# Row maxima turned in fp32 in two groups of eight heads and split afterwards, with x1's scaling on ScalarE and fewer router steps

### What does this kernel compute?

```python
attn = jnp.einsum('bhqd,bhkd->bhqk', q, k) * scaling      # q, k after rope
probs = jax.nn.softmax(attn, axis=-1)
out = jnp.einsum('bhqk,bhkd->bhqd', probs, v)             # v = x @ v_w.T + v_b
x = _layernorm(x + out @ out_w.T + out_b)
...
p = jax.nn.sigmoid(x @ gate_w.T)
p = p / jnp.sum(p, axis=-1, keepdims=True)
w, idx = jax.lax.top_k(p, TOPK)                           # 16 experts, TOPK = 2
w = w / jnp.sum(w, axis=-1, keepdims=True)
inter = jax.nn.silu(gate) * up                            # gate, up = x @ gate_up_proj[e]
y = jnp.einsum('eti,eih->eth', inter, down_proj)
x = _layernorm(x + combine of y by w)
```

### What does the change do?

The maxima stay in fp32. ScalarE writes each group of eight heads twice side by side, TensorE transposes the 16 columns in fp32, ScalarE copies the result as bf16 (`max_hi`), and one VectorE operation makes the bf16 rows from `max_hi` and the fp32 result: the rounded maximum in the first eight rows and the remainder in the other eight. There are two groups in place of four; `mt0` stands at the end of step 4 and `mt1` at the end of step 0 of the next iteration. The first scores pair that needs `mt0` is at step 6, and the first that needs `mt1` at step 2. x1's scaling (by `rstd`, with `shift` = -mean*rstd from GpSimd), the eviction of V and the copy of the first expert's number are on ScalarE. V's bias is multiplied by the output weights once and added to the output bias. The router ranks by -(1 + exp(-logit)).

```diff
 UNITS = [
-    (0, "qk0", 0), (0, "lg", 5), (0, "mt3", 3),
+    (0, "qk0", 0), (0, "lg", 5), (0, "mt1", 3),
     (1, "tr0", 4), (1, "tr1", 4), (1, "pv0", 3),
-    (2, "at", 4), (2, "pv1", 3), (2, "mt0", 2), (2, "ps", 6),
+    (2, "at", 4), (2, "pv1", 3), (2, "ps", 6),
     (3, "tp0", 1), (3, "op", 4),
-    (4, "tp1", 1), (4, "qk1", 0), (4, "tp2", 1),
-    (5, "mt1", 2), (5, "vv", 2), (5, "pv2", 3),
-    (6, "mt2", 2), (6, "pv3", 3),
-    (7, "xt", 4),
+    (4, "tp1", 1), (4, "qk1", 0), (4, "tp2", 1), (4, "mt0", 2),
+    (5, "pv2", 3),
+    (6, "vv", 2),
+    (7, "pv3", 3), (7, "xt", 4),
 ]
 NAMES = [u[1] for u in UNITS]
 LAG = {u[1]: u[2] for u in UNITS}
 BANK = {name: n % 2 for n, name in enumerate(NAMES)}
 MAXLAG = 6
 ITERATIONS = B + MAXLAG
-ROUTE_STEPS = 11
+ROUTE_STEPS = 6
 ...
-        negmax = sb("negmax", [P, ST, H])
-        mplanes = sb("mplanes", [P, 4, ST, 2, 4], BF16)
-        mT = sb("mT", [8, 4, S], BF16)
+        negmax = sb("negmax", [P, ST, 2, 8])
+        max_twice = sb("max_twice", [P, ST, 2, 16])
+        max_hi = sb("max_hi", [16, 2, S], BF16)
+        mT = sb("mT", [16, 2, S], BF16)
 ...
                     pool.tensor_scalar(vareps[:], moments[:, :, 1], 1.0, EPS, ALU.mult, ALU.add).then_inc(s_ve, 1)
-                    pool.wait_ge(s_ve, b + 1)
+                    if b >= 1:
+                        pool.wait_ge(s_x1, ST * b)
+                    pool.tensor_scalar(shift[:], moments[:, :, 0], -1.0, 0.0, ALU.mult, ALU.add).then_inc(s_ve, 1)
+                    pool.wait_ge(s_ve, 2 * b + 2)
                     pool.tensor_tensor(rstd[:], vareps[:], half_neg[:, 0:ST], ALU.pow).then_inc(s_rstd, 1)
+                    pool.wait_ge(s_rstd, b + 1)
+                    pool.tensor_tensor(shift[:], shift[:], rstd[:], ALU.mult).then_inc(s_shift, 1)
 ...
+            def normalise(b):
+                act.wait_ge(s_shift, b + 1)
+                for t in range(ST):
+                    nc.scalar.activation(x1[:, ST * b + t, 0:D], y[:, t, :], ACT.Identity, scale=rstd[:, t:t + 1],
+                                         bias=shift[:, t:t + 1]).then_inc(s_x1, 1)
+
+            def maxima_twice(b, g):
+                act.wait_ge(s_red, 16 * b + 8 * g + 8)
+                nc.scalar.copy(max_twice[:, :, g].rearrange("p t (l h) -> p t l h", l=2),
+                               negmax[:, :, g].unsqueeze(2).to_broadcast([P, ST, 2, 8])).then_inc(s_twice, 1)
+
+            def first_expert(b):
+                act.wait_ge(s_route, ROUTE_STEPS * b + 5)
+                nc.scalar.copy(x1[:, ST * b:ST * b + ST, D + 1], best_i[:, :, 0]).then_inc(s_first, 1)
 ...
+                    if step == 0 and runs(i, 3):
+                        maxima_twice(i - 3, 1)
+                    if step == 4 and runs(i, 2):
+                        maxima_twice(i - 2, 0)
 ...
-                            empty(i, name, mT[:, g, :], unit(name, BF16)[0:8, 0:S])
+                            is_filled(act, i, name)
+                            nc.scalar.copy(max_hi[:, g, :], unit(name)[0:16, 0:S]).then_inc(s_mhi, 1)
 
                             was_emptied(act, i, name)
-                            act.dma_start(stacks[QROWS:SROWS, (u + ulag) % 2, 0, g // 2, 4 * (g % 2):4 * (g % 2) + 4, :],
+                            act.dma_start(stacks[QROWS:SROWS, (u + ulag) % 2, 0, g],
                                           mT[:, g, :]).then_inc(s_mrows[g], 16)
+                        elif name == "vv":
+                            if i - ulag >= 2:
+                                act.wait_ge(filled["pv3"], i - ulag - 1)
+                            empty(i, name, V[:, u, :, :, 0:DH], unit(name).rearrange("p (t h d) -> p t h d", t=ST, h=H))
 ...
+                    if step == 5 and runs(i, 4):
+                        normalise(i - 4)
+                    if step == 4 and runs(i, 5):
+                        first_expert(i - 5)
 ...
-                V_.tensor_reduce(negmax[:, :, h], ps_max[:, h % 2], X, ALU.max, negate=True).then_inc(s_red, 1)
-
-            def max_planes(b, g):
-                dve.wait_ge(s_red, 16 * b + 4 * g + 4)
-                m = negmax[:, :, 4 * g:4 * g + 4]
-                V_.tensor_copy(mplanes[:, g, :, 0, :], m).then_inc(s_mhi, 1)
-                dve.wait_ge(s_mhi, 4 * b + g + 1)
-                V_.tensor_tensor(mplanes[:, g, :, 1, :], m, mplanes[:, g, :, 0, :], ALU.subtract).then_inc(s_mpl, 1)
+                if b >= 1 and h % 8 == 0:
+                    dve.wait_ge(s_twice, 2 * (b - 1) + h // 8 + 1)
+                V_.tensor_reduce(negmax[:, :, h // 8, h % 8], ps_max[:, h % 2], X, ALU.max, negate=True).then_inc(s_red, 1)
 
             def unit_out(i, u, name):
                 b = i - LAG[name]
@@ -577,10 +611,14 @@
                     if i >= 1:
                         dve.wait_ge(s_rope, 16 * (b - 1) + 8 * t + 3)
                     V_.tensor_tensor(qk[:, t], unit(name), bqk_sb[:], ALU.add).then_inc(emptied[name], 1)
-                elif name == "vv":
-                    V_.tensor_tensor(V[:, u, :, :, 0:DH], unit(name).rearrange("p (t h d) -> p t h d", t=ST, h=H),
-                                     bv_sb[:].rearrange("p (h d) -> p h d", h=H).unsqueeze(1).to_broadcast([P, ST, H, DH]),
-                                     ALU.add).then_inc(emptied[name], 1)
+                elif name[:2] == "mt":
+
+                    g = int(name[2])
+                    dve.wait_ge(s_mhi, 2 * b + g + 1)
+                    if b >= 1:
+                        dve.wait_ge(s_mrows[g], 16 * b)
+                    V_.scalar_tensor_tensor(out=mT[:, g, :], in0=max_hi[:, g, :], scalar=c("lower")[0:16, :],
+                                            in1=unit(name)[0:16, 0:S], op0=ALU.mult, op1=ALU.add).then_inc(emptied[name], 1)
 ...
-            def normalise(b):
-                dve.wait_ge(s_rstd, b + 1)
-                for t in range(ST):
-                    V_.tensor_scalar(x1[:, ST * b + t, 0:D], y[:, t, :], moments[:, t, 0:1], rstd[:, t:t + 1],
-                                     ALU.subtract, ALU.mult).then_inc(s_x1, 1)
-
             def route(b, n):
 
                 at = ROUTE_STEPS * b
                 if n == 3:
+
                     dve.wait_ge(emptied["lg"], b + 1)
-                    V_.tensor_scalar(sig_1[:], sig[:], 1.0, None, ALU.add).then_inc(s_route, 1)
+                    V_.tensor_scalar(odds[:], sig[:], -1.0, -1.0, ALU.mult, ALU.add).then_inc(s_route, 1)
                 elif n == 4:
                     dve.wait_ge(s_route, at + 1)
-                    V_.reciprocal(chance[:], sig_1[:]).then_inc(s_route, 1)
+                    for t in range(ST):
+                        V_.max(best[:, ST * b + t, :], odds[:, t, :]).then_inc(s_route, 1)
                 elif n == 5:
-                    dve.wait_ge(s_route, at + 2)
-                    V_.reduce_sum(sig_sum[:, 0], chance[:], X).then_inc(s_route, 1)
+                    dve.wait_ge(s_route, at + 3)
+                    if b >= 1:
+                        dve.wait_ge(s_first, b)
+                    for t in range(ST):
+                        V_.max_index(best_i[:, t, :], best[:, ST * b + t, :], odds[:, t, :]).then_inc(s_route, 1)
                 elif n == 6:
-                    dve.wait_ge(s_route, at + 3)
-                    V_.reciprocal(sig_sum[:, 1], sig_sum[:, 0]).then_inc(s_route, 1)
-                elif n == 7:
-                    dve.wait_ge(s_route, at + 4)
-                    V_.tensor_tensor(chance[:], chance[:], sig_sum[:, 1].unsqueeze(2).to_broadcast([P, ST, E]),
-                                     ALU.mult).then_inc(s_route, 1)
-                elif n == 8:
                     dve.wait_ge(s_route, at + 5)
-                    for t in range(ST):
-                        V_.max(best[:, ST * b + t, :], chance[:, t, :]).then_inc(s_route, 1)
-                elif n == 9:
-                    dve.wait_ge(s_route, at + 7)
-                    for t in range(ST):
-                        V_.max_index(best_i[:, t, :], best[:, ST * b + t, :], chance[:, t, :]).then_inc(s_route, 1)
-                elif n == 10:
-                    dve.wait_ge(s_route, at + 9)
                     V_.tensor_tensor(picked[:], c("expert").unsqueeze(1).unsqueeze(1).to_broadcast([P, ST, TOPK, E]),
                                      best_i[:, :, 0:TOPK].unsqueeze(3).to_broadcast([P, ST, TOPK, E]),
                                      ALU.is_equal).then_inc(s_route, 1)
-                    V_.tensor_copy(x1[:, ST * b:ST * b + ST, D + 1], best_i[:, :, 0]).then_inc(s_route, 1)
-                elif n == 11:
-                    dve.wait_ge(s_route, at + 11)
+                elif n == 7:
 ...
+                if i == 1:
+                    dve.wait_ge(s_bias, 1)
+                    V_.tensor_tensor(bo_sb[:], ps_max[:, 0, 0, :], bo_sb[:], ALU.add).then_inc(s_bo, 1)
 ...
-                if pair % 2 == 0:
-                    pe.wait_ge(s_mrows[pair // 2], 16 * b + 16)
+                if pair % 4 == 0:
```

(92 more changed lines are left out.)

### What did one profiled run look like?

How to read it: one execution, slowest core, us unless ns; L and a number is a source line. 1 busy time by engine, 2 the same in 40 slices (tenths; PEclk the granted TensorE clock), 3 DMA queues, 4 the chain that set the end, 5 groups by cost and what they waited for, 6 DMA issues and landing times.

```text
span 717.9 us, 14784 instructions
## 1 busy us (share of the span) xinstructions
PE 556.7 (78%) x4100; PEld 380.7 (53%) x4101; DVE 518.6 (72%) x1425; ACT 294.0 (41%) x524; POOL 407.9 (57%) x473
## 2 busy tenths in 40 slices
PE   4588899999898898898898898725999999990000
PEld 1245565655655655655655665513877778770000
DVE  6287788889889889889889877341455556464998
ACT  0135555555555555545555654310333333340000
POOL 1776776687787787787887523361355455451000
PEclk9579999999999999999999999855999999995555
DMA  8264535352452452452352440416445454447813
GB/s 295 67 213 120 153 100 159 90 151 60 118 149 63 113 151 61 116 146 67 115 139 55 119 129 31 146 60 174 136 141 161 133 144 149 132 125 251 305 67 109
DMA packets 104409, 93.55 MB, mean 130 GB/s; under 512 B 11632, under 2 KB 94832, under 8 KB 104048
## 3 DMA queue, kind: packets, MB, share of 16 engines
q1 hardware_dynamic: 96544, 72.55, 35.2%
q0 software_dynamic: 6912, 18.95, 7.7%
q10 hardware_dynamic: 896, 1.32, 0.7%
HBM read 44.21 MB, written 27.36 MB: 100 GB/s over the span
## 4 chain that ended last, share of the span: by engine, by line
PE 50%; DVE 32%; issue 6%; DMA 3%; SPq 3%; ACT 2%; POOL 1%; ACTq 1%; POOLq 0%; DVEq 0%
PE ps_score L967 11%; DVE negmax L563 7%; PE ps_unit L875 6%; PE ps_unit L985 5%; PE ps_score L821 5%; PE ps_max L833 5%; PE ps_unit L846 5%; PE ps_unit L897 4%; DVE planes L770 3%; DVE mplanes L568 3%; PE ps_score L959 3%; PE ps_unit L890 2%; DVE mplanes L570 2%; DVE attn L589 2%; DVE z_stats L776 1%
## 5 line engine op out<-in xcount | busy, mean ns | idle before, releaser
L563 DVE TENSOR_REDUCE negmax<-ps_max 128x2 f32<-128x512 f32 x256 | 171.4, 684 | 30.8 <-PE ps_max L833 29.6
L464 ACT ACTIVATE probs<-ps_score 128x1024 f32<-128x1024 f32 x128 | 130.9, 1025 | 45.4 <-PE ps_score L821 39.5
L443 POOL DMA_INDIRECT ys_dram<-planes,answer_i x80 | 76.5, 956 | 85.9 <-DVE planes L737 71.9
L833 PE MATMUL ps_max<-stacks 96*128 96x256 bf16 x512 | 100.6, 280 | 7.9 <-DMA stacks<-planesT 5.2
L967 PE MATMUL ps_score<-wgu,V 128*128 x320 | 87.8, 398 | 0.0
L821 PE MATMUL ps_score<-stacks 98*128 98x256 bf16 x512 | 77.4, 273 | 0.0
L411 POOL DMA_INDIRECT xs_dram<-x,slot_i x64 | 63.2, 987 | 18.8 <-issue 17.1
L875 PE MATMUL ps_unit<-probs,V 128*32 128x256 f32 x1024 | 68.5, 385 | 5.5 <-DVE attn L589 4.7
L846 PE MATMUL ps_unit<-wqk,xT_qk 128*128 128x512 f32 x128 | 67.8, 658 | 5.9 <-DMA bqk_sb<-in_bqk 5.8
L720 DVE COPY V<-ps_max 128x128 f32<-128x128 f32 x80 | 23.4, 292 | 63.4 <-PE ps_max L979 63.2
L455 ACT COPY planesT<-ps_unit 128x1024 bf16<-128x1024 bf16 x48 | 48.4, 1009 | 45.7 <-PE ps_unit L860 33.6
(11 more groups left out here) (130 smaller groups left out, 1070.5 us busy)
## 6 DMA issues: line engine op xcount, KB each, us to landing
stacks<-planesT SPq DMA_DIRECT2D x384, 64.0 KB
probs<-xs_dram SPq DMA_DIRECT2D x80, 129.0 KB, 2.1
xT_qk<-in_xT SPq DMA_DIRECT2D x16, 256.0 KB, 3.5
wgu<-in_gup SPq DMA_DIRECT2D x4, 1024.0 KB, 8.1
xT_v<-in_xT SPq DMA_DIRECT2D x16, 256.0 KB, 3.8
xn<-in_x SPq DMA_DIRECT2D x16, 256.0 KB, 4.1
wgu<-ys_dram SPq DMA_DIRECT2D x4, 1024.0 KB, 12.1
stacks<-ys_dram SPq DMA_DIRECT2D x4, 1024.0 KB, 13.4
```

Of the source, the lines that this page charges most:

```text
L443: pool.indirect_dma_start(out=ys_dram, out_offset=bass.IndirectOffsetOnAxis(ap=answer_i[:, u4:u4 + 1], axis=0), in_=yb[:, u4, :], in_offse ...
L464: nc.scalar.activation(probs[:, slot], ps_score[:, pair % 2], ACT.Exp, scale=SCALE).then_inc(s_exp, 1)
L563: V_.tensor_reduce(negmax[:, :, h], ps_max[:, h % 2], X, ALU.max, negate=True).then_inc(s_red, 1)
L833: mm = T.matmul(ps_max[:, head % 2, qt, :], stacks[0:QROWS, par, 0, head // 8, head % 8, qt * P:(qt + 1) * P], stacks[0:QROWS, par, 1, hea ...
```

### What were the times without the change?

| | |
|---|---|
| time, median of 3 runs (lowest to highest) | 720.01 us (719.26 to 720.14) |
| the profiled execution: its time, its span | 719.83 us, 717.9 us |
| busy over the span: PE, PEld, DVE, ACT, POOL | 556.7, 380.7, 518.6, 294.0, 407.9 us |
| window 196 to 228 us (32 us): PE, DVE, ACT, POOL busy | 29.07, 28.68, 18.11, 24.22 us |
| one run of 16 matmuls of a `pv` unit on the chain of waits | 1.00 to 1.04 us |
| a max-scores head (two matmuls), a scores pair (four) on the same chain | 0.22 to 0.34 us, 0.44 to 0.54 us |
| transposes of the maxima, 128x128 bf16 (L866), mean | 219 ns |
| transposes of 128x128 fp32 (L890), mean | 272 to 280 ns |
| median landing of a 129 KB load in the second stage | 2.1 us |
| V's bias add (L581), one of 128x512 fp32 on DVE | 678 ns |
| expert number copied into x (L646), one on DVE | 704 ns |

### What was predicted before the run?

It took TensorE as the floor, about 24 us of a 26.5 us iteration, with VectorE adding some 2 us of waits. Terms -1.9 - 0.7 + 1.3 = -1.3 us per iteration gave -21 us: 699 us, range 684 to 713.

### Faster or slower?

New time over old: 1.0193, so slower.

The changed kernel takes 735.71 us (median of 4, 730.35 to 742.6) against 720.08 us of the kernel before on the same chip. The ratio is 1.0193, 95% interval 1.0134 to 1.0253: slower, by 1.3 to 2.5%. (The ratio leaves out the run of 742.6 us, which was in a slow state, with a granted clock of 0.887 against 0.898 to 0.908 in the others.)

What follows compares the result with a forecast made beforehand.

Steps and rivals of the forecast that it cites:

- the new wait: First stage, TensorE between mt0 and its scores: a 3.4 us chain against about 2 us of work, 1.3 us stall per iteration.
- The other two terms: First stage, per iteration: 1.9 of TensorE's 2.2 us of waits gone, and 0.7 us less TensorE time on transposes.
- the forecast of -21 us: First stage: -1.3 us per iteration over 16 to 18 full iterations gives -21 us, second stage unchanged.
- a lighter VectorE would stop holding TensorE up: First stage: VectorE falls from 24 to about 16.5 us per iteration, removing 1.9 of 2.2 us of TensorE's waits.
- VectorE's saving: First stage, per batch: VectorE loses 8.4 us of maxima, x1, V, expert and router operations, gains two evictions of 0.36 us.
- TensorE's saving on the transposes: First stage: eight bf16 transposes of 219 ns become four fp32 ones of 272 ns, 0.7 us off TensorE.
- The way to the other side: ScalarE waits for VectorE and GpSimd, exponentials slip, TensorE stalls over 3 us at both groups: about 727 us; slower, chance 0.10.

### Why was the prediction wrong?

It forecast 699 us, faster, and the kernel takes 735.7.

**The main cause** is that TensorE, in its fixed order, reaches the scores before their two rows of maxima have landed. It stands 40.1 us for them in 27 waits where the kernel before had none. With the rows sent well ahead and every operation kept, the kernel takes 690.5 us, 45 us less, and the wait is gone. (Some 10 of these 45 us are not waits but less busy time of TensorE. Its granted clock, which had fallen to 0.89 in one stretch of 32 us and to 0.95 in two, was 1.00 in all three without the wait.) Three things make up the wait. V's product was moved out of the gap between the transposes and the scores: putting it back takes the changed kernel to 722.2 us, and moving it out of the gap in the kernel before, with two groups already late, costs 7.4 us. The chain from the start of the transposes to the DMA grew from 0.9 to 1.6 us with VectorE's operation in it; no run priced that alone. And the second group's DMA lands later than the first's: between 200 and 300 us it took 3.5, 2.6 and 3.4 us against 2.3, 2.3, 1.9 and 2.5 us, and while the pipeline filled it once took 5.1 and once 4.7 us. Transposing late was not enough in itself: the kernel before with two of its groups as late took 720.5 us, as before.

**The term that failed most is the new wait: it was foreseen, and mis-sized.** The prediction took 1.3 us of stall per iteration, from a chain of 3.4 us after `mt0` against 2 us of TensorE's work. It measured 40.1 / 16 = 2.5 us per batch. For the first group the sum was nearly right: in the iteration that was read the rows landed 3.5 us after the transposes ended, TensorE had 2.0 us of work and stood 1.58 us, and the first group's waits sum to 26.6 us, 1.7 us per batch. (The parts of the chain were less right: 0.3 us in which ScalarE was still copying planes and 0.47 us for VectorE's operation, put at 0.36, were made up by issue and landing together, 2.27 us and not 2.6.) What failed is that only this group was counted. The second group has more of TensorE's work in its gap and waits all the same, 13.5 us in all, because its landing takes longer. And the first iterations cost more than the full ones, of which alone the prediction counted 16 to 18: 14.9 us of wait fell before 150 us, and 11.3 of the 15.8 us by which the last batch is late were lost before the first batch reached x1T.

The other two terms, savings of 1.9 us per iteration on TensorE's waits and of 0.7 us on the transposes, were too large as well. Against the forecast of -21 us the last batch is 15.8 us late. Of these 37 us the rows' wait is 19 us, the other waits are 9 us and TensorE's busy time is 9 us, each taken as measured less forecast over 16 batches.

The Trainium skill, in DMA: Bandwidth & Descriptors, Anatomy of one DMA, gives a DMA from GpSimd a fixed cost of about 2.0 us whatever its size; the rows' DMAs are issued by ScalarE, and the traces agree at the low end, 2.27 us for 8 KB, and do not at the high end, 3.49 us. The same page, under Issuing engines are not separate DMA queues, says that DMAs issued from different engines share the same 16 DMA engines. This view of the DMA engines in the kernel after, 220 to 232 us in 40 slices of 0.3 us, agrees: they are seven to nine tenths busy from 225.7 to 228.1 us, and the rows issued at 225.50 landed at 228.99.

```profile
DMA  0006687469647946933799999973000000000000
```

SyncE had issued three loads of 256 KB for a coming batch between 223.5 and 224.7 us, just ahead of the rows. While the first group's rows were under way, from 213.1 to 215.4 us, the engines were between 0 and 7 tenths busy, some 3 in the mean. That this traffic is what delays the rows was not tried by a run.

**That a lighter VectorE would stop holding TensorE up** was the prediction's source of gain, and it is not what the runs show. The other waits did fall, by 21.8 us or 1.4 us per batch, of the 1.9 us forecast. But with the old maxima path and order kept and VectorE relieved of 58 us by the rest of the change, the kernel took 729.6 us, slower than before, with the wait for the attention rows still at 15.3 us. With the maxima path and order changed alone and the rows sent early, it took 693.1 us against 690.5 us for all parts together. So it was not VectorE's busy share. In the kernel before, two maxima operations of up to 1.20 us stood in VectorE's order right before the attention rows that TensorE waited for, and the maxima path takes them away; this reading of the traces fits both runs, but no run moved these two operations alone. The order has a part in it too: with only the order of the units changed and the planes kept, this wait fell from 14.5 to 7.0 us, while the waits for VectorE's maxima grew from 2.5 to 11.9 us. Why relieving VectorE costs 1.4% on the old path and nothing on the new one stays open.

**VectorE's saving** was put at 8.4 us less 0.7 us per batch and was (518.6 - 430.4) / 16 = 5.5 us. The means came from one window of 32 us: 679 ns for the plane subtraction, 824 ns for x1, 704 ns for the expert copy. Over the whole run of the kernel before they were 517, 747 and 538 ns. The last section shows what such a mean depends on: whether GpSimd is at work at that moment.

**TensorE's saving on the transposes**, put at 0.7 us per batch, was half of that: those of the maxima kept TensorE busy for 17.8 us before and 12.2 us after, 0.35 us per batch. Means of single matmuls overlap and can't be summed. Two bf16 transposes took 0.27 us together and two fp32 ones 0.39 us, so eight against four is 1.1 against 0.8 us. And the total fell by 2.1 us only, because other matmuls took longer in the changed kernel; with the rows sent early it was 11.7 us below the kernel before.

**The way to the other side** was named, 727 us with a chance of one in ten, but half of its mechanism was wrong: ScalarE's wait for VectorE ahead of each DMA cost nothing (690.3 us without it, 690.5 us with it). It was TensorE's wait for the landing alone, 1.7 and 0.8 us per batch at the two groups and not 3 us at both.

### What carries over to other kernels?

When a transfer sits between two units of an engine that runs in order, count the chain from the first unit to the landing, in both the full and the filling iterations, and against that engine's work in between; a unit that moves out of the gap is part of the change even when nothing depends on it. Take from a busy share only that an engine could be the limit: the operations that stand right ahead of the awaited one in its order decide, and removing work elsewhere on that engine may gain nothing. If a change shows a new wait and a hidden gain, send the awaited data from an older buffer to price the wait before the schedule is rebuilt; here that showed 690 us. (The rows were another batch's maxima. What is subtracted cancels in a softmax, so the result stays right, but the guard against overflow is lost.)

### What did the runs show of the hardware that was not expected?

A DMA of 8 KB issued by ScalarE landed after 1.9 to 2.8 us in one place of the iteration and after 2.0 to 5.1 us in another, over the iterations that were read.

Small VectorE operations vary several times in length between executions of the same form, and GpSimd's operations go with it. The two that make the planes, 8 elements per partition, took from 0.17 to 1.20 us. Of their 128 executions in the kernel before, 55 took over 0.25 us. All 55 began while a tensor operation of GpSimd was running, and 52 of them ended within 0.05 us after it did (the other three fell into two operations that the view shows as one); of the other 73, 59 began while none ran. From the kernel before (start us, us, engine, line, what):

```profile
212.67 1.28 POOL L424 TENSOR_TENSOR xb<-xn,bo_sb 128x512 f32<-128x512 f32 x1
...
213.61 0.38 DVE L568 CAST mplanes<-negmax 128x8 bf16<-128x8 f32 x1
213.91 1.27 POOL L267 TENSOR_TENSOR rope_a<-qk,cst 128x512 f32<-128x512 f32 x1
214.02 1.19 DVE L570 TENSOR_TENSOR mplanes<-negmax,mplanes 128x8 bf16<-128x8 f32 x1
...
215.13 0.17 DVE L619 TENSOR_SCALAR sig<-sig 128x32 f32<-128x32 f32 x1
```

So what such an operation costs depends on when it falls, and taking one away can give back 1.2 us or only 0.17. In the same way the first router operation, 32 elements per partition, had a mean of 177 ns before (L619, above) and 509 ns after (L654), where most of its executions fall into an operation of GpSimd:

```profile
L654 DVE TENSOR_SCALAR odds<-sig 128x32 f32<-128x32 f32 x16 | 8.2, 509 | 6.8 <-ACT sig L538 6.8
```

No run moved GpSimd's work, so this rests on the times of the traces alone. VectorE's operation on the new path, which has one input in PSUM, took 467 to 470 ns in all 32 executions, though 26 of them began during an operation of GpSimd.

The time of the changed kernel also spreads more, 730.4 to 737.1 us against 719.3 to 720.6 us before, and goes with the granted clock (0.908 at 730.4 us, 0.898 at 737.1 us).
